# Constants on ScalarE's queue, warm-up products, and a last pass with its rows formed two groups ahead

**Profiler page.** How to read it: one execution, slowest core, us unless ns; L and a number is a source line. 1 busy time by engine, 2 the same in 40 slices (tenths; PEclk the granted TensorE clock), 3 DMA queues, 4 the chain that set the end, 5 groups by cost and what they waited for, 6 DMA issues and landing times.

```text
span 3425.4 us, 43999 instructions
## 1 busy us (share of the span) xinstructions
PE 3236.0 (94%) x13948; PEld 2296.2 (67%) x13948; DVE 2302.2 (67%) x6124; ACT 1182.8 (35%) x2124; POOL 1980.3 (58%) x1746
## 2 busy tenths in 40 slices
PE   7888899999999999999989999998999999989989
PEld 4566566677766667776667767776677767746566
DVE  7898888854544444544578878887677667659941
ACT  3343233233323333332334444333443444312210
POOL 3210177777777777777557777775777777400000
PEclk9999999999999999999999999999999999989999
DMA  3332122222322222232345555555555555312234
GB/s 113 114 99 94 43 38 50 44 45 44 72 60 41 48 50 47 40 85 41 92 124 150 150 146 144 147 152 151 154 159 158 168 151 157 108 64 72 76 114 148
DMA packets 226436, 338.52 MB, mean 99 GB/s; under 512 B 52502, under 2 KB 180009, under 8 KB 225956
## 3 DMA queue, kind: packets, MB, share of 16 engines
q0 software_dynamic: 67840, 119.33, 16.3%
q1 hardware_dynamic: 120452, 161.93, 14.6%
q10 hardware_dynamic: 37920, 54.45, 5.0%
HBM read 247.40 MB, written 87.29 MB: 98 GB/s over the span
## 4 chain that ended last, share of the span: by engine, by line
PE 64%; POOL 14%; DVE 12%; issue 5%; DMA 2%; ACT 2%; DVEq 0%; ACTq 0%
PE bank_a L1726 16%; PE bank_v L1741 15%; POOL arena L782 14%; PE bank_e L1783 6%; PE bank_a L1643 3%; PE bank_v L1671 3%; PE bank_v L1631 3%; PE bank_v L1802 3%; PE bank_v L1714 3%; PE bank_a L1572 3%; PE bank_v L1892 3%; PE bank_v L1814 2%; DVE acc L1110 1%; ACT arena L842 1%; DMA arena<-gather_table,arena 1%
## 5 line engine op out<-in xcount | busy, mean ns | idle before, releaser
L816 POOL DMA_INDIRECT edge_records<-acc x800 | 963.5, 1204 | 419.8 <-issue 419.8
L782 POOL DMA_INDIRECT arena<-gather_table,arena x880 | 942.4, 1071 | 355.6 <-issue 259.2
L1741 PE MATMUL bank_v<-W_sb,gT 128*125 128x256 f32 x3200 | 740.6, 383 | 0.0
L1726 PE MATMUL bank_a<-hT,W_sb 128*128 128x500 f32 (+1 forms) x1664 | 710.6, 575 | 5.7 <-ACT gT L842 4.6
L1741 PEld LDWEIGHTS bank_v<-W_sb,gT 128*125 128x125 f32 x3200 | 587.8, 188 | 104.1 <-issue 22.7
L1726 PEld LDWEIGHTS bank_a<-hT,W_sb 128*128 128x128 f32 x1664 | 317.3, 193 | 311.2 <-issue 289.6
L1783 PE MATMUL bank_e<-arena 128*125 128x260 f32 x1760 | 442.0, 394 | 0.0
L842 ACT ACTIVATE gT<-bank_a,cols 128x500 f32<-128x500 f32 (+1 forms) x416 | 273.3, 661 | 408.9 <-PE bank_a L1726 408.0
L1783 PEld LDWEIGHTS bank_e<-arena 128*125 128x125 f32 x1760 | 314.4, 188 | 43.6 <-issue 1.4
L842 ACT ACTIVATE hT<-bank_a,cols 128x500 f32<-128x500 f32 (+1 forms) x208 | 144.9, 747 | 485.5 <-PE bank_a L1572 468.3
L1184 DVE TENSOR_TENSOR arena<-arena 128x1024 f32<-128x1024 f32 x220 | 267.9, 1218 | 0.0
(11 more groups left out here) (283 smaller groups left out, 4283.1 us busy)
## 6 DMA issues: line engine op xcount, KB each, us to landing
residual<-xs SPq DMA_DIRECT2D x60, 500.0 KB
xs<-residual SPq DMA_DIRECT2D x60, 500.0 KB
arena<-edge_rows ACTq DMA_DIRECT2D x220, 125.0 KB
queries<-qT_out SPq DMA_DIRECT2D x48, 500.0 KB, 3.0
qT_in<-queries ACTq DMA_DIRECT2D x39, 500.0 KB
arena<-gather_table,arena POOLq DMA_INDIRECT x880
edge_records<-acc POOLq DMA_INDIRECT x800
slice_weights<-arena SPq DMA_DIRECT2D x12, 1000.0 KB, 5.0
```

The costliest lines, as they stand in the source:

```text
L782: e.indirect_dma_start(g_of(j)[:, i, :], None, table_d, bass.IndirectOffsetOnAxis(ap=node[:, TE * j + i:TE * j + i + 1].bitcast(I32), axis ...
L816: e.indirect_dma_start(rec_d, bass.IndirectOffsetOnAxis(ap=pos_i[:, f:f + 1], axis=0), r3[:, f, :], None).then_inc(d_rec, 16)
L1726: o = e.matmul(b[:, 0:n], W[:, k, f * P:(f + 1) * P], hv[:, k, 0:n], start=k == 0, stop=k == KC - 1)
L1741: o = e.matmul(b[0:R, i % 2 * D:(i % 2 + 1) * D], gv[:, f, i * R:(i + 1) * R], W2_sb[:, f * D:(f + 1) * D], start=False, stop=f == FB - 1 ...
```

**Timings so far.**

| what | us |
|---|---|
| median of 3 runs | 3423.72 |
| the profiled execution's own time | 3427.19 |
| its span in the profile | 3425.4 |
| PE busy (matmuls) | 3236.0 (94%) |
| DVE (VectorE) busy | 2302.2 (67%) |
| ACT (ScalarE) busy | 1182.8 (35%) |
| PE busy from 3080 to 3100 us, the slice pass at its steady pace | 19.35 of 20 |
| DVE busy in the same stretch | 18.77 of 20 |
| PE busy from 3020 to 3060 us, and granted clock in its four 10 us stretches | 25.60 of 40; 0.85, 0.50, 0.67, 0.50 |
| DVE busy from 60 to 80 us and from 100 to 140 us | 19.04 of 20; 37.02 of 40 |

**Task.**

```python
xn = layernorm(x)
x = x + gnn(xn, [src, dst], edge_weight) + mix(xn)        # mix: 4 blocks of linear attention and feed-forward
h = layernorm(x)
w = softmax((h @ W_x + b_x) @ W_slice / temperature)      # slice weights, 8 heads x 64
norm = w.sum(nodes)
token = (h @ W_fx + b_fx)^T w / (norm + 1e-5)             # slice tokens
out_slice = softmax(q k^T) v                              # attention among the 64 tokens of a head
x = x + (w . out_slice) @ W_out + b_out
```

**Modification.** Six small moves. The constants' columns (`craw`), `wx`, the temperature and `wsl2` are loaded from ScalarE's queue. PE runs 32 products of two constant tiles ahead of its first wait for data, and in the first `feats` waits for the bias only before the product that reads it. The statistics of group 2 are taken together with those of group 1. In the slice pass the transposes become a stage of their own, `slice_t`, one group ahead of the logits, with two buffers for their result and four for `h3`; joins run two groups ahead. The rows of group 1 are loaded into `ek`, a buffer of the fourth block, one group earlier. In `tokens` the bias term of all eight halves is formed first, and each half then takes one operation.

```diff
-    beside.append((added - 14.0, ("join", 0)))
+    beside.append((added - 13.0, ("join", 0)))
+    beside.append((added - 3.5, ("slice_t", 0)))
     beside.append((added - 3.5, ("join", 1)))
...
     for s in range(NGR + 1):
         if s < NGR:
             order.append(("slice_logits", s))
-        if 2 <= s + 1 < NGR:
-            order.append(("join", s + 1))
+        if s + 1 < NGR:
+            order.append(("slice_t", s + 1))
+        if s + 2 < NGR:
+            order.append(("join", s + 2))
...
-        h3 = [h1b[0], h1b[1], h2b]
+        h3 = [h1b[0], h1b[1], h2b, ek]
+        h3_of = lambda s: h3[s % 4][0:R, :]
+        h3T_of = lambda s: (hT1, hT2)[s % 2]
...
-        x_of = lambda p, s: xs[use(p, s) % 3]
+        x_of = lambda p, s: ek[0:R, :] if (p, s) == (DEPTH + 1, 1) else xs[use(p, s) % 3][:, :]
...
@@ SyncE, load_x @@
-                    if before[0] <= DEPTH:
+                    if (p, s) == (DEPTH + 1, 1):
+
+                        e.wait_ge(v_done, attend_end(LAST, PRE))
+                    elif before[0] <= DEPTH:
                         e.wait_ge(*x_stored(*before))
                     else:
                         e.wait_ge(join_set, before[1] + 1)
+                        if before[1] == 1:
+                            e.wait_ge(*x_stored(DEPTH, PRE))
...
@@ SyncE: these go to ScalarE's queue, ahead of its first eviction @@
-            for i, a in enumerate((ln1_g, ln1_b, ln2_g, ln2_b)):
-                e.dma_start(craw[i * NLN:(i + 1) * NLN, :], a.rearrange("l (c p) -> (l c) p", p=P)).then_inc(d_cols, 16)
-            e.dma_start(craw[4 * NLN:4 * NLN + DEPTH * FB, :], b1.rearrange("l (c p) -> (l c) p", p=P))\
-                .then_inc(d_cols, 16)
-            e.dma_start(craw[NCOL - PAIRS:NCOL, :], b_x.rearrange("(q p) -> q p", p=P)).then_inc(d_cols, 16)
...
-            e.dma_start(wx, W_x.rearrange("(c p) n -> p c n", p=P)).then_inc(d_ws, 16)
-            e.dma_start(rtemp, temperature.rearrange("a h b c -> (a h b c)").partition_broadcast(P)).then_inc(d_ws, 16)
-            e.wait_ge(v_const, 1)
-            for i in range(2):
-                e.dma_start(wsl2[i * 64:(i + 1) * 64, i * 64:(i + 1) * 64], W_slice).then_inc(d_ws, 16)
...
@@ SyncE, total @@
-                    if s == PRE:
+                    if s == PRE - 1:
+                        e.wait_ge(*x_stored(DEPTH, 1))
                         load_x(DEPTH + 1, 1, x_d[DEPTH % 2])
...
-                elif stage == "slice_logits" and at[0] + 2 < NGR:
-                    s, = at
-                    e.wait_ge(*x_stored(DEPTH, s + 2))
-                    load_x(DEPTH + 1, s + 2, x_d[DEPTH % 2])
+                elif stage == "slice_logits":
+                    for s in ((2, 3) if at[0] == 0 else range(at[0] + 3, min(at[0] + 4, NGR))):
+                        e.wait_ge(*x_stored(DEPTH, s))
+                        load_x(DEPTH + 1, s, x_d[DEPTH % 2])
...
@@ VectorE @@
                 elif stage == "x_t":
                     s, = at
-                    if 1 <= s < END:
+                    if 2 <= s < END:
                         input_statistics(s + 1)
...
                     if s == 0:
                         input_statistics(1)
+                        input_statistics(2)
...
@@ VectorE, tokens @@
-                    for q in range(PAIRS):
-                        b = full(n + q)
-                        for i in range(2):
-                            rows, o = slice(i * 64, (i + 1) * 64), half(part(tok, q), i)
-                            step(e.scalar_tensor_tensor(o, bfx[rows, (2 * q + i) * 64:(2 * q + i + 1) * 64],
-                                                        norm[rows, q:q + 1], half(b, i), ALU.mult, ALU.add))
-                            t = e.tensor_scalar(o, o, rn[rows, q:q + 1], None, ALU.mult)
-                        t.then_inc(v_done, 1)
+                    for q, i, rows in halves:
+                        t = e.tensor_scalar(half(part(tok, q), i), bfx[rows, (2 * q + i) * 64:(2 * q + i + 1) * 64],
+                                            norm[rows, q:q + 1], None, ALU.mult)
+                    step(t)
+                    for q, i, rows in halves:
+                        b, o = full(n + q), half(part(tok, q), i)
+                        t = e.scalar_tensor_tensor(o, half(b, i), rn[rows, q:q + 1], o, ALU.mult, ALU.add)
+                        if i == 1:
+                            t.then_inc(v_done, 1)
...
@@ TensorE @@
             e.wait_ge(p_const, 1)
+
+            e.wait_ge(v_const, 1)
+            for i in range(WARM):
+                e.matmul(bank_e[0][:, 0:P], bd32[:, :], ident[:, :], start=True, stop=True)
             e.wait_ge(d_cols, 96)
...
                     if s == 0:
                         e.wait_ge(wf_set, 1)
-                        e.wait_ge(bias_set, 1)
...
+                        if s == 0 and i == 0:
+                            e.wait_ge(bias_set, 1)
                         e.matmul(b[0:R, 0:WF], ones3[:, 0:R], bias_rows(BFEAT, WF), start=False, stop=True)\
                             .then_inc(a_full, 1)
...
+                elif stage == "slice_t":
+                    s, = at
+                    e.wait_ge(h1_set, nth(DEPTH, s))
+                    transposed(na, by_tile(h3_of(s)), tiles(s))
                 elif stage == "slice_logits":
                     s, = at
-                    hv = by_chunk(hT1[:, :])
-                    e.wait_ge(h1_set, nth(DEPTH, s))
-                    transposed(na, by_tile(h3[s % 3][:, :]), tiles(s))
+                    hv = by_chunk(h3T_of(s)[:, :])
```

More of the change, by code:

```diff
@@ L45, in build_program @@
     TH = TE // 2
+    WARM = 32
     BLK, HB = TE * P, TH * P
@@ L279, in build_program @@
                "h1_t": lambda *a: KC, "keys": lambda *a: 1, "feats": lambda s: tiles(s), "finish": lambda *a: KC + 1,
-               "h2_t": lambda *a: KC, "up": lambda *a: 1, "rows": lambda: 2 * -(-RC // 4), "slice_logits": lambda *a: KC,
+               "h2_t": lambda *a: KC, "up": lambda *a: 1, "rows": lambda: 2 * -(-RC // 4), "slice_t": lambda *a: KC,
                "slice_sums": lambda *a: PAIRS, "tokens": lambda: PAIRS + 6 + PAIRS // 2}
@@ L868, in fetch_q @@
                     .then_inc(q_loaded(l, s)[0], 16)
+            for i, a in enumerate((ln1_g, ln1_b, ln2_g, ln2_b)):
+                e.dma_start(craw[i * NLN:(i + 1) * NLN, :], a.rearrange("l (c p) -> (l c) p", p=P)).then_inc(d_cols, 16)
+            e.dma_start(craw[4 * NLN:4 * NLN + DEPTH * FB, :], b1.rearrange("l (c p) -> (l c) p", p=P))\
+                .then_inc(d_cols, 16)
+            e.dma_start(craw[NCOL - PAIRS:NCOL, :], b_x.rearrange("(q p) -> q p", p=P)).then_inc(d_cols, 16)
+            e.dma_start(wx, W_x.rearrange("(c p) n -> p c n", p=P)).then_inc(d_ws, 16)
+            e.dma_start(rtemp, temperature.rearrange("a h b c -> (a h b c)").partition_broadcast(P)).then_inc(d_ws, 16)
+            e.wait_ge(v_const, 1)
+            for i in range(2):
+                e.dma_start(wsl2[i * 64:(i + 1) * 64, i * 64:(i + 1) * 64], W_slice).then_inc(d_ws, 16)
             n = a_at[("setup",)]
@@ L979, in _ @@
                                  scale=-1.0 / 20.0).then_inc(w_exp, 1)
+                elif stage == "slice_t":
+                    s, = at
+                    transposed(n, h3T_of(s), tiles(s))
                 elif stage == "slice_logits":
@@ L982, in _ @@
                     o = sws[s % 2][:, 0:tiles(s) * SL]
-                    transposed(n, hT1, tiles(s))
                     e.wait_ge(v_done, v_end("slice_logits", s))
@@ L1478, in _ @@
                     step(scale(nt, st))
-                    apply(x1, by_tile(h3[s % 3][:, :]), nt).then_inc(h1_set, 1)
+                    apply(x1, by_tile(h3_of(s)), nt).then_inc(h1_set, 1)
                 elif stage == "slice_logits":
@@ L1514, in _ @@
                     step(e.reciprocal(rn, rn))
+                    step(e.tensor_tensor(norm, norm, rn, ALU.mult))
                     e.wait_ge(d_bfx, 16)
-                    for q in range(PAIRS):
-                        b = full(n + q)
-                        for i in range(2):
-                            rows, o = slice(i * 64, (i + 1) * 64), half(part(tok, q), i)
-                            step(e.scalar_tensor_tensor(o, bfx[rows, (2 * q + i) * 64:(2 * q + i + 1) * 64],
-                                                        norm[rows, q:q + 1], half(b, i), ALU.mult, ALU.add))
-                            t = e.tensor_scalar(o, o, rn[rows, q:q + 1], None, ALU.mult)
-                        t.then_inc(v_done, 1)
+                    halves = [(q, i, slice(i * 64, (i + 1) * 64)) for q in range(PAIRS) for i in range(2)]
+                    for q, i, rows in halves:
[7 more added lines that the diff above has]
+                            t.then_inc(v_done, 1)
                     b = full(n + PAIRS)
@@ L1800, in _ @@
                             if i == 0:
-                                e.wait_ge(a_done, na + k + 1)
```

(3 more changed lines are left out.)

**Estimate beforehand.** PE, busy 94% of the span, was taken as the bound, so only its idle time and the slow clock after it could be won. Terms 6 + 10 + 7 + 2 = 25 us gave 3399 us, 8 times in 10 between 3386 and 3411.

**After the run.** The kernel needs nearly the same time, 0.46% less.

| | before | after |
|---|---|---|
| median of the runs compared, us | 3427.23 (8 runs, 3419.3 to 3436.0) | 3413.92 (8 runs, 3404.9 to 3415.8) |
| ratio, after to before | | 0.9954, 95% interval 0.9940 to 0.9967 |
| profiled execution, its span, us | 3427.19, 3425.4 | 3415.83, 3414.1 |

The kernel became faster by 0.46%, 15.8 us (11 to 21 us by the interval). The forecast was 3399 us and 25 us of gain.

A forecast was written before the change was run, and what follows sets the result against it.

The forecast's parts named there:

- the start: Kernel start: group 2's early statistics remove nearly all of 4.0 us, later bias wait 1.5, faster products 1 to 3; 6 us.
- the entry of the slice pass: Entry of the slice pass: loading group 1's rows into `ek` ends a 25 us loss; net gain 10 us after a new stall.
- `tokens`: In `tokens`: eight halves of 0.28 us, two dependent steps long, lie on the chain; one step each saves 2 us.
- steady pace: Steady slice pass: PE lacks 0.65 us in 20, one group's time; one group ahead, this goes in some 11 groups, 7 us.
- new stall: Before the first sums: join 2, ahead of group 0's softmax, waits for rows; about 10 us, again with some slow clock.

**Why the prediction was wrong.**

**Outcome and main cause.** 3399 us and a gain of 25 us were forecast; 3413.9 us and 15.8 us were measured (13.3 us between the medians). The steps that failed are sizes: the start was booked at 6 us and gave 1.7 us when changed alone (between 6.2 us faster and 2.7 slower), the entry of the slice pass at 10 and gave 7.7, `tokens` at 2 and gave 0.4, and 3423.7 us, from which the 25 us were taken off, was itself 3.5 us low. The measured gain is the end of one wait at the entry of the slice pass, and a shorter steady pace behind it. Before, VectorE stood 13.6 us for the rows of group 1, PE behind it 11 us, and the logits after it ran at half clock. With the load of these rows moved ahead and nothing else changed the kernel took 3417.5 against 3427.4 us (ratio 0.9966), and the stretch from group 10's store to the first slice weights shrank from between 98 and 102 us to 82.5 us. With the new order and `tokens` alone (rows formed two groups ahead, transposed one ahead) the ratio was 0.9979. Both together, with the start as before, gave 0.9960, the whole change 0.9954.

**What bounds the kernel.** That PE's idle time and its slow clock are the only things to win was right for the waits at the start and for the entry. In the steady pass it isn't the whole account, as the paragraph on the pace says.

**Start, forecast 6 us, not found in that size.** This step failed. The waits went as said: 4.0 us for group 2's rows to none, 2.3 us for the bias to 0.7. But 1 to 3 us were also booked for products that should run at full pace sooner after 32 products of constants, and nothing of it shows: with these ahead, four products of `feats` still took 2.1 us up to 25 us or later, and without them full pace came anywhere between 22.5 and about 36 us. With the statistics and the bias wait changed alone the ratio was 0.9995 as well, so products of constants and second queue together added nothing. The first rows were worked on at 9.2 and 9.5 us with the constants on a second queue, at 8.3 to 8.5 us in four kernels with the old queue and at 9.0 us in a fifth, so that this may cost some tenths. The Trainium skill, page "DMA: Bandwidth & Descriptors", section "Issuing engines are not separate DMA queues", says that transfers issued from different engines run on the same 16 DMA engines and interleave, and that only issue time is saved. These traces agree as far as they go: the rows didn't come earlier. The change of the start alone gave ratio 0.9995 (0.9982 to 1.0008), 1.7 us; the last store after block 2 came at 1510.8 to 1512.9 us in the three profiled kernels with a changed start and at 1514.1 to 1518.5 us in the four without, 3.5 us apart in the mean. So the middle of the evidence is 2 to 4 us, not 6, and the timings by themselves don't exclude zero.

**Entry of the slice pass, forecast 10 us net of 25.** The forecast was that the early load ends a wait that costs 25 us with the slow clock behind it, and that join 2, now ahead of the softmax of group 0, brings a new stall that takes 15 of them back. The mechanism was right, both sizes were too large, and that their difference came near 10 is in part luck. The stretch from the store of group 10 to the first slice weights took 102.0, 102.4 and 97.9 us in three kernels with the old entry, 93.5 and 92.6 us in two with the new one: 7.7 us gained in the mean. With the early load alone it took 82.5 us, so this load is worth 18.3 us of the stretch, and the new order takes 10.5 us back. Nearly all of that is VectorE's time in join 2. It holds VectorE for 12.9 us, 5.2 of them waiting for rows that come late (13.5 us after the store of the last group was issued, where the forecast took 15.0), and VectorE comes to the softmax 71.6 us after group 10's store instead of 61.3. PE's 5.0 us wait for a bank lies behind this. Three more sets of four products run at 3.8 instead of 2.0 us, but two of them end before PE's wait for VectorE, so these two lengthened nothing.

In the old entry the slow clock did cost time, and that varied: five sets of four products took about 3.8 us in the kernels with 102 us, three in the one with 97.9. In the kernel after, the entry's slow clock follows PE's 3.0 us wait, which ends at 3038.5 us, and still holds behind its 5.0 us wait, which ends at 3055.2 us; the granted clock is 0.50 from 3040 to 3050 us and 0.67 from 3050 to 3060 us. The same 3.0 us wait was followed by one slow set only in the kernel with the early load alone; why is not known. The Trainium skill, page "TensorE: Matmul & The Clock Gate", section "Part 1: The HAM clock gate", puts it as "the default state is throttled, and activity releases the throttle". The entry agrees: the products at half pace are those behind idle gaps of 3 us and more, while at the steady pace, with gaps of 0.3 to 0.4 us, the granted clock stays at 1.00.

**Steady pace, forecast 7 us, and tokens, 2 us.** PE was 0.65 us short of full in 20 us, one group's time, and the forecast was that transposing one group ahead wins all of it. The pace did go from 19.83 to 19.20 us a group. But PE isn't full now: between 3080 and 3220 us it stood 0.64 us per group before, for the normalised and the transposed rows, and stands 0.42 us after, for a bank from VectorE, which is busy 96% of this stretch. The other 0.4 us are in PE's busy time per group, 19.20 us before and 18.78 after. Products that follow others without a wait begin before these end (the logits at 3126.67 us, the transposes ahead of them until 3126.83), which may be the reason; it isn't shown. So the size is right and the account of it only in part. From the first slice weights to the first result it was 253.5 to 255.3 us with the old order and 244.1 to 245.4 us with the new one, 9.5 us less, where 9 were forecast for both terms. But the two parts are other than said: nearly all of it is the pass, whose last three groups gained 3.2 us where some 1.5 were their share, and `tokens` gave next to nothing. Before and after, timelines:

```profile
3292.59 1.34 PE L1827 MATMUL bank_a<-ident,Wqkv 128*128 128x128 f32 x8
...
3294.53 0.27 DVE L1520 SCALAR_TENSOR_TENSOR gT<-W_sb,Wqkv,bank_v 64x64 f32<-64x64 f32 x1 [0.53 <-PE bank_v L1834]
3294.83 0.25 DVE L1522 TENSOR_SCALAR gT<-gT,kst 64x64 f32<-64x64 f32 x1
...
3299.26 0.66 PE L1841 MATMUL bank_a<-ident,gT 128*128 128x128 f32 x4 [2.82 <-DVE gT L1522]
```

```profile
3280.18 1.34 PE L1855 MATMUL bank_a<-ident,Wqkv 128*128 128x128 f32 x8
...
3281.82 2.10 DVE L1537 TENSOR_SCALAR gT<-W_sb,Wqkv 64x64 f32<-64x64 f32 x8
...
3283.96 2.42 DVE L1542 SCALAR_TENSOR_TENSOR gT<-bank_v,kst,gT 64x64 f32<-64x64 f32 x8
...
3286.43 1.11 PE L1869 MATMUL bank_a<-ident,gT 128*128 128x128 f32 x4 [1.12 <-DVE gT L1542]
```

From PE's transposes of the sums to its transposes of the tokens it is 6.67 us before (3292.59 to 3299.26) and 6.25 us after (3280.18 to 3286.43). The forecast took one of two operations for saved. Both are still there, eight of 0.26 us that form the bias term and eight of 0.30 us that use it. They were taken apart, but the bias term needs the sum of the slice weights, which VectorE has only at 3281.8 us. PE's first twelve products of the halves run from 3281.36 us for 1.5 us, while the bias terms take until 3283.9 us, so almost nothing of them ran in a gap. All seven profiled kernels agree: 6.66 or 6.67 us in the four with the old step, 6.25 or 6.26 in the three with the new one. This step failed as well, by 1.6 us.

**The sum.** The traces give the whole slice pass 17.3 us against 19 forecast. The timings give it 13.7 us (8.6 to 18.5), which allows both, and the early load alone 11.7 us (6.5 to 16.8), less than the 18.3 us of the stretch it acts on; against the shortest of the three old stretches it is 15.4 us, which the interval allows. This difference wasn't settled. What is seen is that the part with the edges, between the stores after block 2 and after block 4, scatters: from 1514 to 2972 us in the kernel before, all seven kernels have the same work in the same order, and took 1457.3, 1464.3, 1458.0, 1460.1, 1455.9, 1463.7 and 1459.4 us. One profile can't tell a gain of a few us from this. In the profiled execution after, it hides 7 us of the gain; with the start changed alone this part took 1460.1 us and showed no such loss, so it isn't put down to the change.

**The level.** The forecast was taken off 3423.7 us, the median of three runs of before. With more runs that kernel stood at 3427.2 to 3428.5 us. Of the 14.9 us by which 3399 us missed 3413.9 us, 3.5 us are this level. The rest is the gain: about 25 us forecast, 13.3 us between the medians and 15.8 us by the ratio. The start accounts for 2 to 4 us of it, the entry for 2 and `tokens` for 1.6; the remainder is the open difference between traces and timings. The range was drawn around too large a sum and ended 3 us short.

**What to carry to other kernels.**

When a stage boundary has a long wait, ask which load ends it and when that load could have been issued. Here a free buffer and a few changed lines gave 11.7 of the 15.8 us of a change six parts large. A stage formed further ahead costs its whole length once, at the fill (here 12.9 us of VectorE with the wait in it, 10.5 us on the way to the first slice weights), and if its input is the last thing stored there, it holds every bank behind it. One could fill the pipeline in the old order and go ahead from the second group on; no run here tried that. An operation split in two is saved only if the first half has its inputs before the wait ends; look up when they are there.

**What was not expected of the hardware.**

- Products of constants from 2.7 to 12.9 us didn't keep TensorE at full pace for the real ones. Eight transposes took 1.29 us at 18.2 us in the whole change after them, but 1.93 us in the kernel with the start alone, and the products of `feats` at 19.6 to 25 us ran at 0.52 us each, as in the kernel before. PE had been idle 3.9 and 5.5 us in between.
- In the kernel before, the granted clock is shown as 1.00 from 0 to 30 us, while four products of 264 columns took 2.1 us there and 1.16 us later. In this first stretch the lengths of the products tell the pace, and the clock column didn't; in the kernel after, with products from 2.7 us on, it reads 0.95 from 10 to 20 us and 0.54 from 20 to 30.
- The moment of full pace after the start lay between 22.5 and about 36 us in the five kernels without products of constants.
- The same instructions in the same order took 1455.9 to 1464.3 us in the edge part, a scatter of 8.4 us in 1460. PE's largest waits there stand behind VectorE's additions to `acc`: 18 to 26 us in all, by kernel.
